# Early loads in another order, and a signal of its own for one half of the gate's weights

**Profiler page.** How to read it: one execution, slowest core, us unless ns; L and a number is a source line. 1 busy time by engine, 2 the same in 40 slices (tenths; PEclk the granted TensorE clock), 3 DMA queues, 4 the chain that set the end, 5 groups by cost and what they waited for, 6 DMA issues and landing times.

```text
span 313.8 us, 6434 instructions
## 1 busy us (share of the span) xinstructions
PE 294.8 (94%) x2628; PEld 200.5 (64%) x2628; DVE 178.3 (57%) x328; ACT 122.7 (39%) x249; POOL 76.0 (24%) x104
## 2 busy tenths in 40 slices
PE   7799999999998999999999898999999999999993
PEld 3588844864776556565675464776566667876682
DVE  0569979779146777545857618843872136324431
ACT  2245251320553465175354574368127613122110
POOL 5002488301520533040010034040012111530013
PEclk9899999999999999999999999999999999999999
DMA  7999500100000000000000011012002201220001
GB/s 266 343 398 428 222 1 0 3 2 1 2 2 2 0 3 2 0 2 2 2 0 2 2 37 65 16 57 69 0 17 70 69 17 67 69 83 2 0 3 48
DMA packets 9707, 18.61 MB, mean 59 GB/s; under 512 B 2766, under 2 KB 6351, under 8 KB 9296
## 3 DMA queue, kind: packets, MB, share of 16 engines
q1 hardware_dynamic: 7088, 13.84, 11.6%
q0 software_dynamic: 1408, 3.15, 3.3%
q10 hardware_dynamic: 1184, 1.23, 1.3%
HBM read 15.33 MB, written 3.29 MB: 59 GB/s over the span
## 4 chain that ended last, share of the span: by engine, by line
PE 76%; DVE 8%; ACT 4%; issue 3%; DMA 3%; POOL 3%; SPq 1%; POOLq 0%; DVEq 0%
PE wide L1064 68%; PE wide L1100 3%; ACT probs L733 3%; DMA near<-in_near 3%; DVE mx L924 2%; PE wide L1268 2%; POOL token_at L603 2%; DVE mx L919 2%; PE wide L1395 2%; SPq L529 1%; DVE home L888 1%; PE wide L1219 1%; POOL rstd L595 1%; PE wide L1374 1%; ACT near L748 0%
## 5 line engine op out<-in xcount | busy, mean ns | idle before, releaser
L733 ACT ACTIVATE probs<-wide 128x1024 f32<-128x1024 f32 x56 | 54.6, 1024 | 26.6 <-PE wide L1064 26.6
L924 DVE TENSOR_REDUCE mx<-wide 128x4 f32<-128x1024 f32 x32 | 37.7, 1218 | 12.3 <-PE wide L1064 12.1
L1064 PE MATMUL wide<-qkv,TVL 128*128 128x512 f32 (+1 forms) x128 | 43.4, 488 | 0.4 <-DVE mx L919 0.3
L1064 PE MATMUL wide<-w_up,home 128*128 x128 | 40.2, 456 | 0.9 <-issue 0.7
L1064 PE MATMUL wide<-home,near 32*128 32x256 f32 (+2 forms) x528 | 39.6, 372 | 1.5 <-ACT home L767 0.8
L919 DVE TENSOR_REDUCE mx<-wide 128x4 f32<-128x1024 f32 (+1 forms) x24 | 28.2, 1218 | 18.2 <-PE wide L1064 18.2
L1064 PEld LDWEIGHTS wide<-qkv,TVL 128*128 128x128 f32 x128 | 23.5, 190 | 14.6 <-issue 13.0
L1064 PE MATMUL wide<-near,home 32*128 32x512 f32 (+1 forms) x256 | 31.0, 569 | 0.5 <-ACT near L710 0.4
L1064 PEld LDWEIGHTS wide<-home,near 32*128 32x128 f32 (+1 forms) x528 | 23.4, 185 | 12.6 <-issue 4.5
L1064 PEld LDWEIGHTS wide<-w_up,home 128*128 128x128 f32 x128 | 23.1, 190 | 11.8 <-issue 2.1
L629 POOL TENSOR_SCALAR_AFFINE_SELECT probs<-probs 128x512 f32<-128x512 f32 (+1 forms) x24 | 19.3, 814 | 46.5 <-ACT probs L733 46.5
(11 more groups left out here) (154 smaller groups left out, 417.6 us busy)
## 6 DMA issues: line engine op xcount, KB each, us to landing
w_up<-in_up SPq DMA_DIRECT2D x2, 1380.0 KB, 16.9
near<-in_near SPq DMA_DIRECT2D x4, 384.0 KB, 7.1
qkv<-in_qkv SPq DMA_DIRECT2D x2, 768.0 KB, 13.2
w_down<-in_down SPq DMA_DIRECT2D x1, 1536.0 KB, 22.2
X<-in_x SPq DMA_DIRECT2D x4, 256.0 KB, 11.8
x_rows<-X SPq DMA_DIRECT2D x4, 256.0 KB, 2.4
x_rows<-home SPq DMA_DIRECT2D x4, 256.0 KB, 2.1
norm_w<-in_norm_w SPq DMA_DIRECT2D x1, 512.0 KB, 9.5
```

Source lines behind the costliest of these rows:

```text
L733: act.activation(probs[slot][:], wide[place[scores, b, u // 2][u % 2 * 2] // 2][:], ACT.Exp).then_inc(done[name].sem, 1)
L924: dve.tensor_reduce(mx[:, b, n, 2 * hf:2 * hf + 2, 2 * ip:2 * ip + 2], wide[place["p1c", b, u // 2][u % 2 * 2] // 2][:].rearrange("p (j h ...
L1064: return nc.tensor.matmul(out, lhsT, rhs, start=start, stop=stop, skip_group_check=True, **kw)
```

**Old kernel.**

- time, median of 3 runs: 316.52 us (316.18 to 316.63)
- the profiled execution's own time: 315.53 us
- its span: 313.8 us
- TensorE matmuls busy: 294.8 us (94%)
- VectorE busy: 178.3 us (57%)
- ScalarE busy: 122.7 us (39%)
- GpSimd busy: 76.0 us (24%)
- granted TensorE clock, mean: 0.994
- chain of waits, TensorE's share of the span: 76%

**Reference program.**

```python
def _L0_xattn_ref(hidden_states, memory, W_mem, W_gate, b_gate, norm_w):
    D = hidden_states.shape[-1]
    memory_proj = jnp.einsum('bme,de->bmd', memory, W_mem)
    scores = jnp.einsum('bnd,bmd->bnm', hidden_states, memory_proj) / jnp.sqrt(jnp.float32(D))
    attn = jax.nn.softmax(scores, axis=-1)
    memory_context = jnp.einsum('bnm,bmd->bnd', attn, memory_proj)
    gate_input = jnp.concatenate([hidden_states, memory_context], axis=-1)
    gate = jax.nn.sigmoid(jnp.einsum('bnf,df->bnd', gate_input, W_gate) + b_gate)
    fused = hidden_states + gate * memory_context
    return _rmsnorm(fused, norm_w)
...
# second layer, per batch: rms_norm, q k v of one of two experts per token, causal self attention with
# rotary positions (16 heads), dense, cross attention to the same memory (16 heads), cdense,
# rms_norm, and a gated MLP of one of the two experts per token
```

**Change tried.** The loads on SyncE's queue are issued in another order. The folded half of the gate's weights moves behind near[1] and gets a semaphore of its own, `folded_loaded`; w_gateT and w_memT move behind near[2]; near[2] moves ahead of them and of X[0]; near[3] and memT[3] move ahead of norm_w, the mask and the positions. `product` waits for the folded half alone, and `gate` waits for the two others. The loads, their sizes and the work of every engine stay the same.

```diff
         first_loaded, const_loaded, gate_loaded = Signal("first_loaded"), Signal("const_loaded"), Signal("gate_loaded")
-        parts_loaded = Signal("parts_loaded")
+        parts_loaded, folded_loaded = Signal("parts_loaded"), Signal("folded_loaded")
...
             load(near[0][:, 0:3 * S], t["near"][0], in_loaded[0])
-            load(w_gate_mem, t["w_gate"][:, DC:2 * DC], gate_loaded)
             load(near[1][:, 0:3 * S], t["near"][1], in_loaded[1])
+            load(w_gate_mem, t["w_gate"][:, DC:2 * DC], folded_loaded)
+            load(memT[:, 1], t["memT"][1], memT_loaded[1])
+            load(near[2][:, 0:3 * S], t["near"][2], in_loaded[2])
             load(w_gateT[:], t["w_gate"][:, 0:DC], gate_loaded)
             load(w_memT[:], t["w_memT"], gate_loaded)
-            load(memT[:, 1], t["memT"][1], memT_loaded[1])
+            load(memT[:, 2], t["memT"][2], memT_loaded[2])
             load(X[:, 0], t["x"][0], x_loaded[0])
-            load(near[2][:, 0:3 * S], t["near"][2], in_loaded[2])
-            load(memT[:, 2], t["memT"][2], memT_loaded[2])
+            load(near[3][:, 0:3 * S], t["near"][3], in_loaded[3])
+            load(memT[:, 3], t["memT"][3], memT_loaded[3])
             load(norm_w[:], t["norm_w"].partition_broadcast(P), norm_loaded)
             load(maski, t["mask"].partition_broadcast(P), mask_loaded)
             load(posi, t["pos"].partition_broadcast(P), pos_loaded)
-            load(near[3][:, 0:3 * S], t["near"][3], in_loaded[3])
-            load(memT[:, 3], t["memT"][3], memT_loaded[3])
             load(X[:, 1], t["x"][1], x_loaded[1])
...
             def product(_, __):
                 pe.wait_ge(first_loaded.sem, 16)
-                pe.wait_ge(gate_loaded.sem, 3 * 16)
+                pe.wait_ge(folded_loaded.sem, 16)
...
                 wait(done["bias"], 0)
+                pe.wait_ge(gate_loaded.sem, 2 * 16)
                 pe.wait_ge(pick_ready.sem, 4)
```

**Outcome.** The edit hardly moved the run time (-0.42%).

The changed kernel takes 314.75 us (median of 20 runs) against 316.38 us (20 runs) for the kernel before: 1.6 us less by the medians. The comparison of the runs gives 0.9958 of the time, with a 95% interval of 0.9947 to 0.9970, or about 1.3 us less. The forecast was 315.3 us. The profiled execution took 314.78 us, with a span of 312.6 us instead of 313.8. Of the changed kernel's 20 executions 16 had spans of 312.2 to 313.1 us, and four, which took 316.3 to 317.1 us, spans of 314.3 to 314.7; the trace is one of the 16, and what held the four is not shown.

A forecast was written before the change was run, and what follows sets the result against it. TensorE paces the kernel but waits for loads at its start, then VectorE limits; 1.0 us from an earlier transposition plus about 0.4 and 0.3 us from the clock, most reaching the end, give -1.2 us: 315.3 us, between 314.6 and 316.6.

The forecast's parts named there:

- what bounds the start: Around the change TensorE paces the kernel, 294.8 us busy of 313.8, but at its start it waits for loads.
- the gain reaches the end: Behind the kernel's start TensorE and VectorE have hardly any slack, so most reaches the end: -1.2 us.
- y(2) could follow batch 1's scores near 11.3 us: Third batch's first product on TensorE: near[2] comes last by about 10.7 us, so it starts near 11.3, not 13.24.
- 2,176 KB: Loads on near[2]'s queue: the change takes 640 KB of these from in front of near[2], total bytes unchanged.
- the transposition 1.0 us sooner: TensorE's transposition of batch 0's probabilities, limited by VectorE splitting b_gate, starts at 14.1 instead of 15.08 us.
- the clock as a gain of its own: TensorE's transposition and scores: if the clock stays at full speed, about 0.4 and 0.3 us more fall away.
- the forecast's sum: Start of the kernel: 1.0 us from the transposition, about 0.4 and 0.3 us from the clock; -1.2 us at the end.
- The forecast's way to a slower kernel: New idle time, about 1.8 us before the transposition, drops the clock; late mask stalls VectorE: 316.9 us; slower chance 0.09.
- The room that the forecast saw for the mask: On the load queue the mask, behind 512 KB more, has room before VectorE converts it at 19.29 us.

**Why the prediction was right, and which of its steps were not.**

**The main cause.** In the kernel before, two things held TensorE's start up to the same moment, and the change moves both forward; that brings the 1.3 us. One was near[3], which y(3), batch 3's first product, needs: it landed at 17.87 us. The other was TensorE's own work ahead of y(3): y(2), batch 2's first product, four pieces earlier in the fixed order, waited for near[2] until 13.24 us, then it and a part of the work behind it ran at half clock, and all of it was over just then too; y(3) started at 18.02 us. In the kernel after y(2) starts at 11.59, y(3) at 16.89 and the first gate at 17.75 instead of 18.93, and from there on the two traces run 1.18 us apart up to the end.

That near[3] is needed is shown: with near[3] and memT[3] alone back in their old place the kernel takes 0.9993 of the time before (interval 0.9983 to 1.0003), with the whole change 0.9958 (0.9947 to 0.9970). So is the signal: with the new order but product waiting for w_gateT and w_memT too, it takes 1.0017 (0.9998 to 1.0037). What an early near[2] adds is not separated. With near[2] alone put late, 128 KB further back than in the kernel before, it takes 0.9984 (0.9964 to 1.0004), which overlaps both no gain and the whole; the same with idle matmuls on TensorE ahead of y(2) takes 0.9972 (0.9961 to 0.9984), two thirds of the gain with y(2) starting as late as 13.74 us. near[3] alone moved in the kernel before was not run.

**Right: what bounds the start, and that the gain reaches the end.** The forecast said that waits for loads at the start pace TensorE, that y(2) could follow batch 1's scores near 11.3 us (it was 11.59), since 640 KB of loads no longer stand in front of near[2], and that hardly any slack lies behind. (Its 2,176 KB count near[2] itself; 1,792 KB stood in front.) Across eight traced kernels the span less the start of the first gate was 294.8 to 295.0 us: what is gained ahead of that gate is gained whole.

**Mis-sized: the transposition 1.0 us sooner.** The forecast let the transposition of batch 0's probabilities start at 14.1 us, when VectorE has split b_gate, and took b_gate's landing over from the trace before. It started at 14.62, 0.46 us sooner instead of 1.0, because b_gate became usable at 11.49 instead of 10.98 us, though its own queue was left as it was. That one trace was no safe source for it: in the kernel before with idle matmuls on TensorE and every load in its old order, b_gate became usable at 11.51 us. The Trainium skill, DMA: Bandwidth & Descriptors, section "Issuing engines are not separate DMA queues", says that transfers run on the same 16 DMA engines and interleave whichever engine started them. By that rule a load on ScalarE's queue could slip when SyncE's queue is reordered; no run here shows it, since traces with one order differ as much (10.98 and 11.51 us) as those with two. Loading b_gate ahead of the constants did not help: the mask rows, now behind it, held VectorE until 11.22 us, the transposition started at 14.76, and the time was 0.9956 of that before. So in these traces the limit is the last of several loads on that queue. Since the transposition waits for VectorE, y(2)'s start 1.65 us sooner (11.59 instead of 13.24) became only those 0.46 us.

**Failed: the clock as a gain of its own.** The forecast counted 0.7 us, on top of the earlier transposition, for work at half clock (0.50, 1.2 GHz) that would fall away, with nothing else to stop it. In the trace it looks so: from the transposition to the first gate TensorE takes 3.13 us at a clock of 1.00 instead of 3.85, 0.72 us less. But the clock alone gained nothing that the runs could tell. The kernel before, with five idle matmuls that kept its clock at 1.00 and nothing else changed, took 0.9997 of the time (0.9982 to 1.0012): the work ahead of y(3) was over by 17.07 us, as in the kernel after (17.05), and then TensorE waited 1.83 us for near[3]. The changed kernel with near[3] put back had a clock of 1.00 in its trace too, and no gain clear of noise.

**Left out: near[3].** The forecast counted near[3]'s move only as bytes in front of the mask, and put what y(3) needs at nothing. In the trace before, y(3) showed no wait, because the work at half clock ended just when near[3] landed: issued at 6.77 us, 11.1 us to landing, 17.87 us; y(3) at 18.02, right behind batch 0's attention product, am(0):
```profile
17.15 1.03 PE L1064 MATMUL wide<-home,near 128*128 128x256 f32 x4
18.02 1.08 PE L1064 MATMUL wide<-near,w_mem 128*128 128x256 f32 x4
```
The issue and the landing times of the near loads in the kernel before, and then in the kernel after, where near[3] is issued at 5.34 us and lands at 14.74:
```profile
6.77 0.44 SPq L529 DMA_DIRECT2D near<-in_near  x1
...
DMA to landing us min/median/max: 3.6/7.1/11.1
```
```profile
5.34 0.46 SPq L529 DMA_DIRECT2D near<-in_near  x1
...
DMA to landing us min/median/max: 3.6/5.5/9.4
```
Had near[3] stayed, the forecast's sum would have missed by nearly the whole gain (0.9993). That the total came out near the forecast is luck in two ways: the change also moved the load that the sum left out, and the terms, 1.7 us together, had been cut to 1.2 on the ground that most of it reaches the end; in the trace they are 0.46 + 0.72 = 1.18 us, and all of it does.

**The other side.** The forecast's way to a slower kernel was that the clock falls in the new idle time and that the mask comes late. Neither happened in the trace after: the clock was 1.00 after 2.00 us of idle time, and the mask landed at about 18.2 us by its issue (6.87) and landing time (11.3), just as VectorE reached it at 18.16. The room that the forecast saw for the mask is used up.

**What to carry to other kernels.**

Before counting a wait at the head of a fixed order as gained, shift all that follows it by that time and ask which load each next piece needs and when it lands, also where the trace shows no wait: a load that lands just in time is the next limit, and a slow stretch in front of it costs nothing. When loads are reordered, a semaphore shared by several of them must be split where one reader needs only the first. A landing time read from one trace is a sample: here it differed by 0.5 to 1.0 us between two traces with the loads in the same order. Keeping TensorE busy for its clock is worth only what the next load allows.

**What the runs showed of the hardware that was not expected.**

The clock falls at different places in kernels whose starts differ little. In the kernel before it stood at 0.50 from 13.24 us on, after waits of 0.58 and 1.33 us. In the traces of the kernel after and of that with near[3] put back it did not fall in this stretch, in 2.00 and 2.52 us without work. In the traces of three other kernels (near[2] put back; product waiting for all three loads; b_gate sooner) it fell between 7 and 8 us, as in the last, here by stretches (PE, PEld, DVE, ACT and POOL busy, granted clock, DMA share, GB/s):
```profile
7.00:8.00 1.00, 0.59 (x2) 0.54 (x3) 0.00 (x0) 0.26 (x1) 0.00 (x0) 0.78 0.85 255
8.00:9.00 1.00, 1.00 (x4) 0.81 (x3) 0.00 (x0) 0.00 (x0) 0.00 (x0) 0.50 1.04 398
```
There y(0), batch 0's first product, had taken 1.13 us instead of 1.97 in the kernel before, and the wait for ScalarE behind it grew from 0.75 to 1.56 us. With b_gate sooner that fall cost next to nothing: the first gate started at 17.89 us, 0.14 us after the changed kernel's. So the length of one wait did not tell in these traces whether the clock falls. The Trainium skill, TensorE: Matmul & The Clock Gate, section "What's actually happening", says that the window in which TensorE's activity is watched runs free of the program, so that the moment of a transition varies. These traces fit that, with the fall near 13.2 us, between 7 and 8 us or not in this stretch, but they don't show it: each is one execution of a different kernel.
